# Column softmax over 32 heads: straight code for all heads in place of a loop over six

## The edit

The helper that each of the four compute engines calls to lay out its program now emits one segment of all 32 heads (`NHD`), with no loop and with constants for the semaphore counts. The order of the instructions on each engine stays. SyncE's loop is not touched. The last tiles' work after the segments still uses `Segment(N_LOOP - 1, LOOP)`, which gives the same numbers as before.

```diff
         def segments(eng, emit):
-            emit(Segment(None, FIRST))
-            with eng.Fori(0, N_LOOP) as it:
-                emit(Segment(it, LOOP))
+            emit(Segment(None, NHD))
```

## The computation

```python
def _L3_attn_ref(X_embed, Wq, bq, Wk, bk, Wv, bv, Wo, bo):
    N, L, _ = X_embed.shape                       # heads = 16, dh = 8
    Q = X_embed @ Wq + bq
    K = X_embed @ Wk + bk
    V = X_embed @ Wv + bv
    Q = Q.reshape(N, heads, L, dh)
    K = K.reshape(N, heads, L, dh)
    V = V.reshape(N, heads, L, dh)
    scale = np.float32(1.0 / np.sqrt(H))
    Q = Q * scale
    K = K * scale
    scores = jnp.einsum('neax,nebx->neab', Q, K)
    A = jax.nn.softmax(scores, axis=2)
    Out = jnp.einsum('neab,neax->neax', A, V)
    return Out.reshape(N, L, H) @ Wo + bo
```

## Where the time went without the edit

| | us |
|---|---|
| median of 3 runs (lowest, highest) | 6571.62 (6561.44, 6583.52) |
| profiled execution, its own time | 6569.29 |
| its span in the trace | 6567.5 |
| column softmax, first to last start of its maxima | 3804.2 to 5070.6 |
| VectorE busy, whole span | 5103.5 (78%) |
| ScalarE busy, whole span | 4652.0 (71%) |
| TensorE busy, whole span | 4805.5 (73%) |

### One profiled run, no edit

The page is one execution under the profiler, slowest core; times in us unless marked ns, Lnnn a source line. Parts: engine busy times, 40 slices in busy tenths (PEclk is TensorE's granted clock), DMA queues, the critical chain, the costliest instruction groups (busy, mean ns, idle before and its releaser), DMA issues. The chain is left out here.

```text
span 6567.5 us, 77263 instructions
## 1 busy us (share of the span) xinstructions
PE 4805.5 (73%) x21771; PEld 1638.9 (25%) x21771; DVE 5103.5 (78%) x6384; ACT 4652.0 (71%) x6699; POOL 1908.6 (29%) x1305
## 2 busy tenths in 40 slices
PE   4799987869648868523333468888877599999997
PEld 2233332333212212100000112222222333333333
DVE  5699996343557657398898489999998299999997
ACT  3566664424545535699899589999998188888886
POOL 0277763000020000000000000000000099999998
PEclk7899998879769979755555689999999599999999
DMA  0000000000031121100000232233322211111110
GB/s 19 28 1 0 0 0 19 16 0 0 17 108 38 28 47 36 30 0 0 4 0 0 77 39 40 40 40 41 41 40 38 44 23 38 34 35 33 33 33 13
DMA packets 205406, 176.72 MB, mean 27 GB/s; under 512 B 145522, under 2 KB 186750, under 8 KB 196830
## 3 DMA queue, kind: packets, MB, share of 16 engines
q1 hardware_dynamic: 205038, 172.33, 13.3%
HBM read 121.05 MB, written 51.23 MB: 26 GB/s over the span
## 5 line engine op out<-in xcount | busy, mean ns | idle before, releaser
L2183 DVE TENSOR_REDUCE cs_neg<-cs_s_ps 128x1 f32<-128x1024 f32 x1024 | 1185.4, 1215 | 75.2 <-PE cs_s_ps L2047 51.6
L2101 ACT ACTIVATE cs_E<-cs_s_ps,cs_neg 128x1024 f32<-128x1024 f32 x1024 | 1136.3, 1115 | 78.6 <-DVE cs_neg L2183 70.8
L2529 POOL TENSOR_TENSOR da_psum<-da_psum,da_P 128x1024 f32<-128x1024 f32 x384 | 909.3, 2368 | 66.0 <-POOL da_psum L2529 50.4
L1474 PE MATMUL hypb_o_ps<-hypb_P,hypb_vq 128*32 128x512 f32 (+3 forms) x640 | 194.5, 933 | 607.6 <-DVEq L1865 404.0
L2581 DVE TENSOR_TENSOR da_P<-da_P,da_lift 128x1024 f32<-128x1024 f32 x512 | 604.4, 1212 | 0.5 <-PE da_lift L2412 0.5
L2469 ACT ACTIVATE da_P<-da_P 128x1024 f32<-128x1024 f32 x512 | 533.7, 1057 | 95.0 <-DVE da_P L2581 72.8
L2047 PE MATMUL cs_s_ps<-cs_q,cs_k 64*128 64x512 bf16 x2048 | 401.8, 396 | 268.7 <-ACT cs_E L2101 230.5
L2465 ACT ACTIVATE da_P<-da_s_ps 128x1024 f32<-128x1024 f32 x512 | 522.8, 1024 | 97.3 <-DVE da_run L2556 36.2
L2387 PE MATMUL da_s_ps<-da_q,da_k 64*128 64x512 f32 x2048 | 540.4, 632 | 34.4 <-ACT da_P L2465 18.6
L2058 PE MATMUL cs_r_ps<-cs_E,cs_w 128*32 128x512 f32 x4096 | 552.6, 613 | 2.5 <-POOL cs_w L2143 0.9
L673 POOL TENSOR_TENSOR scan_hC<-scan_h,scan_c_sb 128x512 f32<-128x512 f32 x256 | 400.9, 1586 | 497.8 <-DVE scan_h L710 497.8
(11 more groups left out here) (449 smaller groups left out, 9470.7 us busy)
## 6 DMA issues: line engine op xcount, KB each, us to landing
da_q<-qf SPq DMA_DIRECT2D x32, 512.0 KB, 8.8
da_k<-kf SPq DMA_DIRECT2D x32, 512.0 KB, 10.7
cs_q<-q_parts SPq DMA_DIRECT2D x384, 32.0 KB
cs_k<-k_parts SPq DMA_DIRECT2D x384, 32.0 KB
qf<-cs_side_sb SPq DMA_DIRECT2D x32, 256.0 KB, 3.3
kf<-cs_side_sb SPq DMA_DIRECT2D x32, 256.0 KB, 4.5
vf<-cs_side_sb SPq DMA_DIRECT2D x32, 256.0 KB, 5.2
da_v<-vf SPq DMA_DIRECT2D x16, 512.0 KB, 11.4
```

The costliest lines, as they stand in the source:

```text
L2101: act.activation(E[:, seg.slot(t, E_RING), h, :], s_ps[:, seg.slot(u, RING, 2), :], ACT.Exp, bias=neg[:, g, j, h:h + 1], accum_out=z[:, g, ...
L2183: dve.tensor_reduce(neg[:, g, j, h:h + 1], s_ps[:, seg.slot(u, RING, 2), :], AX.X, ALU.max, negate=True).then_inc(maxed, 1)
L2529: pool.tensor_tensor(psum[:, :, :], psum[:, :, :], P[:, g % RING, :, :], ALU.add).then_inc(pooled, 1)
```

## Expected

VectorE was taken to set the stage's pace, so only its idle time could be given back. Four jumps at 7.4 us, 29.5 us in all, came off 6571.6 us to give 6542 us, range 6528 to 6562 us.

## Measured

The kernel now needs 0.5% less time.

| | before | straight code |
|---|---|---|
| median, us (lowest, highest; 6 runs each) | 6572.84 (6561.44, 6583.52) | 6540.86 (6537.34, 6542.10) |
| ratio, 95% interval | | 0.995 (0.9937 to 0.9963) |
| span of the profiled execution, us | 6567.5 | 6537.1 |
| instructions in the trace | 77263 | 73789 |
| stage, first maximum to last `cs_low`, us | 1267.6 | 1244.3 |

What follows compares the result with a forecast made beforehand.

Steps and rivals of the forecast that it cites:

- four jumps at 7.4 us each: Jumps back that begin passes two to five of the stage's loop: 29.5 us in all, all removed by straight code.
- The size, taken from whole heads: Heads 9 to 32 took 957.22 us against 927.7 us at the first pass's 38.66 us a head: 29.5 us.
- the ring filling up again: After VectorE's 4.28 us stop at the first jump, waits of 0.96 and 1.18 us for scores while the ring of three refills.
- Straight code is fed in time: All 32 heads expected to be fed fast enough, since the loop's first pass, run through once, has no such stop.
- The rival, late feeding at 6631 us: 24 newly straight heads fed late, a 7.4 us stop once in two heads, 89 us in all; chance of slower 0.04.
- The missing term: Constants for semaphore counts were said to bring nothing, as the counts are worked out under busy VectorE.

Runs made afterwards that it cites:

- single-pass variant: Against the kernel before: first two heads straight, the other 30 as a loop body run once, on all four engines; 6541.92 us, ratio 0.9949.

## Looking back

### Why the prediction was right, and where a term was missing

The forecast was 6542 us, from four jumps at 7.4 us each, and the measured median 6540.86 us. The main cause of the gain is the one that was named. The loop's body of six heads ran five times, and at each of the four jumps back to its start TensorE, VectorE and ScalarE stood still; straight code has no jump and no stop. In the trace before, the four heads that begin a new pass were 6.9 to 8.2 us longer than the others, 29.9 us in all, and in straight code none of them is.

- **The stops come from the jumps.** With 14 heads straight and only two jumps, two heads were long, 6.1 and 5.9 us, and the time was 6553.7 us. With the loop kept on a single engine the stops came back at the same four places: VectorE alone 5.5 us a jump, TensorE alone 3.3, ScalarE alone 9.4, GpSimd alone nothing. The prices do not add: the three sum to 18.2 us a jump, where all engines together cost 7.5 us. The stops overlap, and ScalarE's is shorter when all jump (6.2 us in the mean) than alone (8.2 us). VectorE's loop or ScalarE's alone brought the whole kernel back to the old time (ratios 0.9996 and 1.0007).
- **Which stop sets the price.** The prediction read the price off VectorE: 4.28 us of stop, then 0.96 and 1.18 us for scores. The size, taken from whole heads, was right, but in the kernel before ScalarE's stop ended last at all four jumps: the first maximum lay ready for 1.4 to 2.6 us before ScalarE took it, where ScalarE took it after 0.09 us with the loop on VectorE alone. And the waits for scores after the stop are not only the ring filling up again: TensorE's granted clock was 0.51 in the 14 us after the first jump and its matmuls took 1.93 us in place of 1.06. What the half clock alone costs was not measured.
- **A taken jump is dear for a body of many instructions.** A loop of two instructions elsewhere in the kernel goes round in 1.33 us, with 0.16 us from the branch to the next instruction. GpSimd's six-head body lasts as long as the others', but has 157 instructions in the trace (VectorE 451, ScalarE 735), and its jump took 0.27 us; so it isn't the length in time that makes a jump dear. The six-head bodies were fetched again in every pass, 12.5 and 12.3 packets of instructions a pass against 12 and 10 in the first. With one engine in the loop, packets of instructions came in during each of its stops, and it went on 1.8 to 2.2 us (VectorE), 1.6 to 1.8 us (TensorE) and 1.45 to 1.59 us (ScalarE) after the last of them was in, though ScalarE's stops ran from 5.89 to 10.89 us. So the stop reads as a wait for code, the jump's target first and on ScalarE more of it after that. The Trainium skill, "Runtime: NRT & Kernel Launch", section "Instruction fetch mechanics", says that a taken branch to a target outside the small window of fetched pages forces a fetch before execution goes on, and that straight code is streamed ahead. The traces agree: up to 10.89 us at a jump, and no stop in 32 straight heads. The profile names no fetch as what ends a stop; the reading rests on these lags at 12 jumps and on the two bodies of few instructions, whose jumps are short. Why ScalarE's second packet began only 2.9 to 6.0 us after its first was in is open.
- **Straight code is fed in time.** This was taken from the loop's first pass, and held: with all 32 heads straight, no head but one was over 38.91 us (39.12). The rival, late feeding at 6631 us, did not come.
- **The missing term.** The prediction said that constants in place of computed semaphore counts bring nothing. They cost: a head takes 38.85 us in straight code and 38.64 us in the loop, 6.6 us over 30 heads. So the stage got 23.3 us shorter, not 29.5. The trace before had it in plain sight: head 2, which was straight code, took 38.84 us; the price of straight code was wrongly read from the loop's first pass, which is run through once but is looped code. With only ScalarE in the loop the short head came back (38.62 us), with only VectorE or TensorE it did not (38.87, 38.85), so it is ScalarE's instructions. Straight code has 17 separate wait instructions a head there that looped code has not; why that makes the head longer stays open.
- **The remaining microseconds.** The stage explains 23.3 us, and with the missing term put in the forecast would have been 6548 us. The medians differ by 32.0 us in one session; in another the single-pass variant, in effect the same straight code, was 26.7 us faster than before. The profiled execution also began the stage 4.0 us earlier and took 3.1 us less after it. In the seven variants beside it, before included, the stage began between 3789.5 and 3814.8 us though the code ahead of it is the same, and what follows took 1495.6 to 1505.7 us, so the earlier start says nothing of the change. The 1492.6 us of straight code after the stage lie 3 us below the shortest of those, but the single-pass variant, with the same code there, took 1495.6 us, as long as before; no part of the gain is shown to lie outside the stage. With two jumps, or with VectorE's or TensorE's loop alone, the median lay 5 to 7 us above what the stage of the one profiled execution accounts for, and that is not explained either. That the forecast met the time within 1.2 us is partly luck: a loss of 6.6 us that was missed and microseconds that the stage doesn't explain cancelled.

### What to carry to other kernels

Look for hardware loops whose bodies have many instructions: the period of the work (here a head) across the back edge against its period inside a pass gives the price of a jump directly, and idle time put down to "issue" at the loop's end marks it. Writing out a loop pays by the number of jumps taken, on every engine whose stop reaches the critical ring; doing it on some engines only may bring nothing, since the stops overlap: with VectorE alone left in the loop nothing was gained. An engine with few instructions in the body can keep its loop, as GpSimd could here. When several engines wait for each other, look which of them starts last although its input lies ready. Price the new code from a stretch that is built like the new code, not from one that is merely run through once.

### What the runs showed of the hardware

- The stop at a jump back over the six-head body (some 230 us) differs by engine and place: VectorE's reads as 4.12 us with the other engines straight, ScalarE's 10.89, 5.89, 7.97 and 7.88 us with the others straight. With all engines in the loop ScalarE had a new exponential 5.5 to 7.2 us after its last instruction, less than three of its four stops alone; why the stop is longer when the others do not jump is open.
- A jump back over a body of few instructions has no such stop: 0.27 us from the branch to the next instruction on GpSimd (157 instructions in the trace of a pass), 0.16 us in a loop of two instructions on ScalarE.
- With one engine in the loop, an engine went on 1.4 to 2.2 us after the last packet of instructions of its stop was in: one of 8 KB for VectorE, two of 8 KB one after the other for ScalarE, one of 16 KB for TensorE.
- With all engines in the loop TensorE's granted clock fell from 2.4 to 1.2 GHz at each jump for some 7 to 14 us; at the first, a group of eight matmuls took 1.93 us in place of 1.06.
- ScalarE with waits on constants made a head 0.22 us longer than with waits on computed counts, though the change took 3474 instructions out of the trace of the whole kernel. Fewer instructions were not faster there.
